# A two-layer graph kernel: the one-hot on GpSimd, the tail in another order, and the rows of graph 0 added by VectorE

## The chip, the cores and the metric

The kernel runs on the 8 cores of one Trainium2 chip. Every core works on two of the 16 graphs and exchanges nothing with the others. The time is that of the slowest core, in microseconds (us). The profile shows one execution, with a span (first to last instruction) and a mean granted TensorE clock for each core.

## What is computed

```python
x = layernorm(x + L0(x, adj))          # x (16, 512, 128), adj (16, 512, 512)
x = layernorm(x + L1(x, adj))
...
# L0: attention with 8 heads of 16, edge bias adj * W_e[h], softmax where adj is not 0
scores = q @ k.T / sqrt(16) + adj * W_e[h]
scores = where(adj != 0, scores, -inf)
out = (softmax(scores) @ v) @ W_o.T
...
# L1: 8 heads, masked = q + k.T + (1 - adj) * -1e9, leaky_relu, softmax
out = sigmoid(concat(attn @ feat_proj) @ fp_w + fp_b + feats)
```

In L1 the factor -1e9 makes the softmax a choice: a node's weight goes to its neighbour with the largest edge. The kernel so replaces L1 by a one-hot matrix (1 where an edge is the largest of its row), which gathers rows of x1, the output of the first layer; a general path (not run on this data) covers other cases. sigmoid(z) is had from tanh(z/2), and the layernorm makes up for its scale.

## The kernel before

Each core holds two graphs (b = 0, 1). Layer 0 runs in 32 steps (`STEPS`), a step for each head, half of the 512 nodes and graph; four steps are a block, so there are 8 blocks, and two blocks (8 heads) complete the rows of one half of one graph. There are four such row groups (`ROWS`, r = 0 to 3). In step s TensorE makes the scores of step s+1 (`scores`) and a quarter of the weighted sums of the block before (`values`, L774), VectorE adds bias and mask (`bias`, L1199, one instruction of 128 x 1024), and ScalarE takes the exponential (L1050). What belongs to a finished row group is laid between: ScalarE copies the sums (`OS`, L1044), TensorE transposes (`outputs_to_rows`, L806), VectorE normalises (`normalise`), TensorE transposes back (`normed_to_columns`, L813), ScalarE copies (`ONT`, L1093), TensorE adds x and multiplies by W_o (`residual`, `project_out`), VectorE takes the statistics (`first_stats`, L1236), GpSimd makes the root and mean (`first_deviations`, L1382 to L1391), and ScalarE (for r = 3 VectorE, L1248) writes x1 (`X`, L1084).

The order on each engine is written out by hand as tests on s. Semaphores with a count join the engines; an engine stops at a wait with all that is queued behind it.

Of the second layer, GpSimd subtracts the row's largest edge from the transposed edges (`below_largest`, L1378, four instructions of 128 x 1024), and ScalarE turns that into the one-hot with a steep Relu (L1076, four instructions). TensorE gathers: for graph 0 four matmul pairs of 512 columns (`gather_both`) in the loop at the steps of `GATHER_AT`, for graph 1 in the tail. ScalarE copies the gathered columns (`GT`, L1102). TensorE then puts x1 plus bias (`XB`, made by GpSimd, L1423) into PSUM by the identity (`rows_in`) and adds the gathered columns times a folded weight (`second_sums`). ScalarE takes tanh (L1106), VectorE adds `XH` = 2 x1 + 1 (also by GpSimd, L1425) and takes statistics (`second_rows`, `second_stats`), GpSimd makes the root (`second_deviations`), and ScalarE (graph 0, L1112) or VectorE (graph 1, `result`, L1278) writes the output, which SyncE stores in three pieces (`PIECES`: graph 0, then the halves of graph 1). VectorE also works out in small instructions (`gaps_reached` to `check_sums`) whether the short cut holds, and TensorE sums that in two tiny matmuls.

Of the kernel before, what the change touches and what calls it, by code (L numbers as in the profile page):

```python
# [15 lines left out]
def gnn_kernel(nc, early, late, folds, adjT, x, adj, fc_w, fc_b, out):  # L16
# [10 lines left out]
    P = 128  # L27
# [9 lines left out]
    STEEP = 1.0e20  # L37
# [19 lines left out]
    SLOTS = STEPS + 16  # L57

    GATHER_AT = (25, 26, 28, 30)

    ONEHOT_AT = (20, 22, 24, 26)

    ctx = ExitStack()
    with ctx:
# [94 lines left out]
        XH = [sb("XH", [P, NT, D])[:], ATM[0][:, N:2 * N].rearrange("p (t d) -> p t d", t=NT)]  # L159
# [78 lines left out]
        less_max = sem("less_max")  # L238
# [416 lines left out]
        def fast_sync(sp):  # L655
# [53 lines left out]
        def fast_tensor(pe):  # L709
# [153 lines left out]
            def rows_in(p, half):  # L863
# [4 lines left out]
                if p == 0:  # L868

                    pe.wait_ge(g_cols, 1)  # L870
                mm(sum_bank[p][:, rows.start * P:rows.stop * P], ident[:], flat3(XB[b][:, rows, :]), True, False)

            def second_sums(p, half):
# [3 lines left out]
                for t in rows:  # L877
                    last = mm(sum_bank[p][:, t * P:(t + 1) * P], GT[:, t * P:(t + 1) * P], wf[:], False, t == rows[-1])
# [22 lines left out]
            for s in range(SLOTS):  # L901
# [59 lines left out]
                for r, (b, half, q) in enumerate(ROWS):  # L961
                    u = HG * q + 6
                    if s == (u + 1 if r < 3 else u - 2):
                        outputs_to_rows(r, 0)
                    if s == u + 1:
                        outputs_to_rows(r, 1)
                    if r == 3 and s == u:
                        rows_in(0, 0)
                    if r == 3 and s == u + 1:
                        second_sums(0, 0)  # L970
                        rows_in(0, 1)
                    if s == (u + 3 if r < 3 else u + 2):
# [3 lines left out]
                    if r == 3 and s == u + 3:
                        second_sums(0, 1)

                        pe.wait_ge(biased, STEPS + 1)
                        for p in (1, 2):  # L980
                            gather(p, PIECES[p][1][0], range(TH_))
                        rows_in(1, PIECES[1][1][0])
# [5 lines left out]
                if s == STEPS + 6:  # L988
                    for p in (1, 2):
                        for j in range(TH_, NT):  # L990
                            gather(p, PIECES[p][1][0], (j,))

                    pe.wait_ge(bad, 1)
                    mm(M_BANK[0][0:B, 0:1], checks[:], ones[:, 0:1]).then_inc(bad_ps, 1)
                    second_sums(1, PIECES[1][1][0])
                    rows_in(2, PIECES[2][1][0])
                    second_sums(2, PIECES[2][1][0])

                    pe.wait_ge(bad_col, 1)
                    mm(M_BANK[0][0:1, P:P + 2 * B + 1], fcol[:], tri[:]).then_inc(order_ps, 1)  # L1000


        def fast_scalar(act):
# [19 lines left out]

            act.wait_ge(consts, CONSTS)
# [10 lines left out]
            for s in range(SLOTS):  # L1035
                if s >= 7 and s % HG == 3 and (s - 7) // HG < len(BLOCKS):
# [7 lines left out]
                    nc.scalar.copy(OS[:, half, g, :], O_BANK[:, (q % 2) * HALF:(q % 2 + 1) * HALF]).then_inc(o_sb, 1)  # L1044
                if s < STEPS:
# [498 lines left out]
```

## Time and profile before

| | us |
|---|---|
| median of 3 runs (lowest, highest) | 97.42 (97.18, 99.12) |
| the profiled execution | 98.04 |
| its span on the slowest core (7) | 96.2 |
| its spans on cores 0 to 7 | 91.0, 92.6, 95.9, 94.2, 91.4, 92.9, 93.2, 96.2 |
| busy on core 7: TensorE, VectorE, ScalarE, GpSimd | 78.6, 68.0, 54.6, 52.8 |

The time of an execution is the slowest core's span and 1.8 us outside it. Seven of the cores run the first 24 steps within 0.6 us of one another and part after them, and core 6 starts its steps 2.1 us later.

### The profile page before, as it was taken

To read this page: it belongs to the slowest core of one execution; us is meant where nothing else is said; L and a number is where in the kernel's file an instruction comes from. 1 tells how busy PE (TensorE), PEld (TensorE's weight loads), DVE (VectorE), ACT (ScalarE), POOL (GpSimd) and SP (SyncE) were. 2 spreads that over 40 slices of the span, in tenths; PEclk is the share of its full clock that TensorE was granted. 3 is DMA by queue.
4 is the path that set the end of the run, shared out by engine and by line. 5 is a ranking of instruction groups with operands and counts; after the bars stand their busy time and mean duration, and the time that the engine had idled before them with its cause. 6 is when DMAs were issued, how large, how long until landed. Compare 5 with 4: busy or idle time off the path is not lost.

```text
span 96.2 us, 1798 instructions; the slowest of 8 cores (91.0 to 96.2 us)
## 1 busy us (share of the span) xinstructions
PE 78.6 (82%) x632; PEld 45.3 (47%) x632; DVE 68.0 (71%) x135; ACT 54.6 (57%) x84; POOL 52.8 (55%) x69
## 2 busy tenths in 40 slices
PE   5698999999879999999997479999999799930000
PEld 5543676456335645655743353443444477720000
DVE  3735799988999999898698407739937477994100
ACT  6025378884766646984559998679664421326000
POOL 6607909988799846939989460504004134367000
PEclk9999999999999999999999966999999999999755
DMA  3979999999996689922000000000000000000350
GB/s 27 326 162 257 328 298 332 247 316 278 345 395 191 145 230 242 114 20 101 15 0 3 0 3 0 7 0 0 0 0 0 0 7 3 0 0 10 80 152 3
DMA packets 7503, 11.16 MB, mean 116 GB/s; under 512 B 440, under 2 KB 4928, under 8 KB 7488
## 3 DMA queue, kind: packets, MB, share of 16 engines
q1 hardware_dynamic: 7488, 10.98, 41.4%
q8 instruction: 7, 0.11, 0.6%
q14 instruction: 8, 0.07, 0.3%
HBM read 8.87 MB, written 2.10 MB: 114 GB/s over the span
## 4 chain that ended last, share of the span: by engine, by line
PE 24%; DMA 21%; POOL 14%; POOLq 9%; issue 9%; ACT 9%; DVE 4%; SPq 1%; DVEq 1%; ACTq 0%
PE shared L607 9%; PE outputs L774 7%; DMA RM<-row_maxima 7%; DMA qk_parts<-SPL 6%; POOL ATM L1360 4%; ACT TE L1050 4%; PE scores L607 4%; DMA early_in<-early 4%; DMA row_maxima<-MXT 4%; POOLq L1385 3%; PE scores L748 3%; POOL RAW L1378 2%; POOL SPL L1370 2%; POOLq L1367 2%; ACT X L1084 2%
## 5 line engine op out<-in xcount | busy, mean ns | idle before, releaser
L1199 DVE SCALAR_TENSOR_TENSOR TE<-ATM,early_in,scores 128x1024 f32<-128x1024 f32 (+1 forms) x31 | 37.8, 1242 | 8.6 <-PE scores L607 7.3
L1050 ACT ACTIVATE TE<-TE 128x1024 f32<-128x1024 f32 (+1 forms) x33 | 33.8, 1031 | 12.5 <-DVE TE L1199 12.1
L1360 POOL TENSOR_TENSOR ATM<-RAW,ZERO 128x1024 f32<-128x1024 f32 x8 | 16.9, 2135 | 9.0 <-DVE ZERO L1180 9.0
L774 PE MATMUL outputs<-TE,V 128*32 128x256 f32 x256 | 20.3, 398 | 0.4 <-ACT TE L1050 0.4
L748 PE MATMUL scores<-QM,KF 32*128 32x256 f32 x128 | 16.8, 400 | 0.7 <-DVE TE L1199 0.6
L748 PEld LDWEIGHTS scores<-QM,KF 32*128 32x128 f32 x128 | 10.4, 184 | 5.8 <-issue 3.0
L1378 POOL TENSOR_TENSOR RAW<-RAW,RM 128x1024 f32<-128x1024 f32 x4 | 9.4, 2370 | 1.6 <-DMA RM<-row_maxima 1.6
L607 PE MATMUL scores<-QK 96*128 96x256 bf16 x64 | 10.3, 285 | 0.0
L774 PEld LDWEIGHTS outputs<-TE,V 128*32 128x32 f32 x256 | 5.4, 109 | 9.3 <-issue 5.6
L1382 POOL TENSOR_SCALAR VAR<-MV 128x2 f32<-128x2 f32 (+1 forms) x7 | 1.5, 213 | 13.3 <-DVE MV L1239 11.2
L607 PEld LDWEIGHTS scores<-QK 96*128 96x128 bf16 x64 | 6.0, 102 | 4.7 <-issue 4.0
L1044 ACT COPY OS<-outputs 128x256 f32<-128x256 f32 x8 | 3.0, 370 | 6.0 <-PE outputs L774 6.0
L1386 POOL TENSOR_TENSOR RS<-VAR,mhalf 128x2 f32<-128x2 f32 (+1 forms) x7 | 5.2, 749 | 1.0
L1213 DVE MAX8 MX<-A 128x8 f32<-128x512 f32 x8 | 5.5, 686 | 0.0
L1423 POOL TENSOR_TENSOR KF<-X,bf 128x256 f32<-128x256 f32 x2 | 1.5, 736 | 5.7 <-ACT X L1084 4.2
L607 PE MATMUL shared<-RAW,X 128*128 128x512 f32 x8 | 4.5, 645 | 0.1
L1076 ACT ACTIVATE RAW<-RAW,ones 128x1024 f32<-128x1024 f32 x4 | 4.5, 1135 | 0.0
L607 PE MATMUL shared<-late_in,ONT 128*128 128x128 f32 x16 | 3.1, 328 | 1.1 <-ACT ONT L1093 1.0
L607 PE MATMUL scores<-RAW,X 128*128 128x256 f32 x16 | 3.9, 386 | 0.0
L607 PE MATMUL scores<-TE 128*128 128x128 f32 x12 | 2.9, 434 | 1.0 <-DVE TE L1500 1.0
L1199 DVE SCALAR_TENSOR_TENSOR TE<-RAW,early_in,scores 128x1024 f32<-128x1024 f32 x2 | 2.6, 1280 | 1.7 <-PE scores L748 1.7
L1180 DVE TENSOR_SCALAR ZERO<-RAW 128x1024 bf16<-128x1024 f32 x4 | 3.7, 932 | 0.0
(140 smaller groups left out, 110.5 us busy)
## 6 DMA issues: line engine op xcount, KB each, us to landing
RAW<-adjT SPq DMA_DIRECT2D x4, 512.0 KB, 10.3
A<-adj SPq DMA_DIRECT2D x2, 1024.0 KB, 15.3
QK<-qk_parts SPq DMA_DIRECT2D x4, 384.0 KB, 5.5
fold_in<-folds SPq DMA_DIRECT2D x2, 512.0 KB, 14.8
qk_parts<-SPL SPq DMA_DIRECT2D x2, 384.0 KB, 4.9
late_in<-late SPq DMA_DIRECT2D x1, 597.0 KB, 9.6
XR<-x SPq DMA_DIRECT2D x2, 256.0 KB, 14.9
qk_parts<-SPL SPq DMA_DIRECT2D x2, 256.0 KB, 5.3
```

What stands on the lines that cost most here:

```text
L607: return nc.tensor.matmul(o, l, r, start=start, stop=stop)
L748: last = nc.tensor.matmul(o, KF[at:at + 32, j * P:(j + 1) * P], QM[G * turned + g][at:at + 32, columns(half)], start=k >= PLAIN, stop=True ...
L774: last = nc.tensor.matmul(o[32 * c:32 * c + 32, :], V[b][:, j, HEADS[g * HG + c], :], TE[(HG * q + c) % RING][:, j * HALF:(j + 1) * HALF], ...
L1044: nc.scalar.copy(OS[:, half, g, :], O_BANK[:, (q % 2) * HALF:(q % 2 + 1) * HALF]).then_inc(o_sb, 1)
L1050: nc.scalar.activation(TE[s % RING][:, e * n:(e + 1) * n], TE[s % RING][:, e * n:(e + 1) * n], ACT.Exp).then_inc(exped, 1)
L1076: nc.scalar.activation(RAW[b][:, half, :], RAW[b][:, half, :], ACT.Relu, bias=ones[:, 0:1], scale=STEEP).then_inc(onehot, 1)
L1180: nc.vector.tensor_scalar(ZERO[b][:, half, :], RAW[b][:, half, :], 0.0, -BIG, ALU.is_equal, ALU.mult).then_inc(zeros, 1)
L1199: nc.vector.scalar_tensor_tensor(TE[k % RING][:, e * n:(e + 1) * n], edges, we[:, h:h + 1], S_PS[k % 2][:].rearrange("p e n -> p (e n)")[: ...
L1213: nc.vector.max(MX[:, b, t, :], A[b][:, t, :]).then_inc(maxed, 1)
L1360: G_.tensor_tensor(ATM[b][:, at:at + NT * HALF], RAW[b][:, half, :], ZERO[b][:, half, :], (ALU.add, ALU.subtract)[sign]).then_inc(masked_p ...
L1378: G_.tensor_tensor(e, e, RM[b][:, columns(half)].rearrange("p (o n) -> p o n", o=1).to_broadcast([P, NT, HALF]), ALU.subtract).then_inc(le ...
L1386: last = G_.tensor_tensor(RS[:, layer, tiles_], VAR[:, layer, tiles_], mhalf[:, 0:tiles_.stop - tiles_.start], ALU.pow)
```

## The change

- GpSimd makes the one-hot in whole: after each subtraction it waits for it (drain) and compares with 0 in a second instruction. ScalarE has none of the four Relus left.
- ScalarE's writes of x1 move in its order (steps 20, 27, 33 for 19, 27, 35), and its ONT copies go ahead of the exponential of their step.
- XH is gone; VectorE computes 2 x1 + tanh in one instruction with two tensors and a factor. The constant 1 drops out in the layernorm.
- For graph 0 TensorE's `rows_in` is gone. VectorE adds XB to the sums out of PSUM and writes to SBUF, and ScalarE's tanh reads that.
- TensorE's work after the last scores stands in one block behind the last `values`; the last gather for graph 0 and the third `project_out` change places.
- VectorE adds the small constant to the variances of the last pieces itself, and GpSimd has one instruction there. The checks move between the other steps. Output of graph 0 is stored first.
- Two of VectorE's `zero_edges` and the four `largest` of graph 1 come one step later.

```diff
-    GATHER_AT = (25, 26, 28, 30)
-
-    ONEHOT_AT = (20, 22, 24, 26)
+    GATHER_AT = (25, 26, 28, 31)
+    STATS_AT = (17, 25, 31)
+    X1_AT = (20, 27, 33)
+    PROJECT_AT = (15, 23, 30)
...
-            for p in (1, 0, 2):
+            for p in range(len(PIECES)):
...
-                    last = mm(sum_bank[p][:, t * P:(t + 1) * P], GT[:, t * P:(t + 1) * P], wf[:], False, t == rows[-1])
+                    last = mm(sum_bank[p][:, t * P:(t + 1) * P], GT[:, t * P:(t + 1) * P], wf[:], p == 0,
+                              p == 0 or t == rows[-1])
...
+                if s == STEPS - 2:
+                    values(q, (j + 1,))
+                if s == STEPS + 3:
+                    outputs_to_rows(3, 0)
+                    outputs_to_rows(3, 1)
+                    second_sums(0, 0)
+                    second_sums(0, 1)
+                    normed_to_columns(3)
+                    bank_for_y(3)
+                    residual(3)
+                    project_out(3)
+                    pe.wait_ge(biased, STEPS + 1)
+                    for p in (1, 2):
+                        gather(p, PIECES[p][1][0], range(TH_))
+                    rows_in(1, PIECES[1][1][0])
+                    for p in (1, 2):
+                        for j in range(TH_, NT):
+                            gather(p, PIECES[p][1][0], (j,))
...
-                    nc.scalar.activation(RAW[b][:, half, :], RAW[b][:, half, :], ACT.Relu, bias=ones[:, 0:1],
-                                         scale=STEEP).then_inc(onehot, 1)
...
+            act.wait_ge(z_rows, 1)
+            nc.scalar.activation(flat3(TH[0]), flat3(TH[0]), ACT.Tanh, scale=0.5).then_inc(z_tanh, 1)
+            gathered_columns(1)
+            gathered_columns(2)
+            tanh_of(1)
+            tanh_of(2)
...
+                if r == 3:
+                    dve.drain()
+                    last = nc.vector.tensor_scalar(VAR[:, 0, tiles_of(half)], MV[:, 0, tiles_of(half), 1], EPS, None, ALU.add)
...
-                nc.vector.tensor_tensor(flat3(U[b][:, rows, :]), flat3(TH[b][:, rows, :]), flat3(XH[b][:, rows, :]),
-                                        ALU.add).then_inc(u_sb, 1)
+                nc.vector.scalar_tensor_tensor(flat3(U[b][:, rows, :]), flat3(X1[b][:, rows, :]), 2.0,
+                                               flat3(TH[b][:, rows, :]), ALU.mult, ALU.add).then_inc(u_sb, 1)
...
-                if s == 7:
+                if s == 8:
                     zero_edges(1, 0)
-                if s == 13:
+                if s == 14:
                     zero_edges(1, 1)
...
+            first_stats(3)
+            dve.wait_ge(z_ps, 1)
+            dve.wait_ge(x1_bf, 2)
+            nc.vector.tensor_tensor(flat3(TH[0]), sum_bank[0], flat3(XB[0]), ALU.add).then_inc(z_rows, 1)
+            first_rows(3)
+            second_rows(0)
+            second_stats(0)
+            check_sums(dve)
+            for p in (1, 2):
+                second_rows(p)
+                second_stats(p)
...
                 G_.tensor_tensor(e, e, RM[b][:, columns(half)].rearrange("p (o n) -> p o n", o=1).to_broadcast([P, NT, HALF]),
-                                 ALU.subtract).then_inc(less_max, 1)
+                                 ALU.subtract)
+                pool.drain()
+                G_.tensor_scalar(RAW[b][:, half, :], RAW[b][:, half, :], 0.0, 1.0, ALU.is_ge, ALU.mult).then_inc(onehot, 1)
...
-            below_largest(0, 0)
-            below_largest(0, 1)
+            largest_edges(0, 0)
             first_deviations(0)
-            below_largest(1, 0)
-            below_largest(1, 1)
+            largest_edges(0, 1)
+            largest_edges(1, 0)
+            largest_edges(1, 1)
```

ScalarE from the exponential of step 19 to the copy for the second row group (step 22); RAW is the one-hot, X_0 is x1 of graph 0, ONT the copy. Before:

```order
L1050 ACTIVATE TE<-TE 128x1024 [waits biased]
L1084 ACTIVATE X_0<-shared,NM,RS 128x128 [waits y_rs]
L1084 ACTIVATE X_0<-shared,NM,RS 128x128
L1050 ACTIVATE TE<-TE 128x1024 [waits biased]
L1076 ACTIVATE RAW<-RAW,ones 128x1024 [waits less_max]
L1050 ACTIVATE TE<-TE 128x1024 [waits biased]
L1069 ACTIVATE fcsq,sq<-shared 128x256 [waits cleared_sq,fold_ps]
L1070 ACTIVATE fcsq,sq<-shared 32x8
L1071 COPY wf<-shared 128x128
L1050 ACTIVATE TE<-TE 128x1024 [waits biased]
L1076 ACTIVATE RAW<-RAW,ones 128x1024 [waits less_max]
L1093 COPY ONT<-shared 128x256 [waits y_ps,on_cols]
```

The same piece of the changed kernel:

```order
L1072 ACTIVATE TE<-TE 128x1024 [waits biased] x2
L1100 ACTIVATE X_0<-shared,NM,RS 128x128 [waits y_rs]
L1100 ACTIVATE X_0<-shared,NM,RS 128x128
L1072 ACTIVATE TE<-TE 128x1024 [waits biased]
L1091 ACTIVATE fcsq,sq<-shared 128x256 [waits cleared_sq,fold_ps]
L1092 ACTIVATE fcsq,sq<-shared 32x8
L1093 COPY wf<-shared 128x128
L1066 COPY ONT<-shared 128x256 [waits y_ps,on_cols]
```

Both Relus are gone, x1 comes an exponential later, and ONT stands ahead of the exponential of step 22 where it stood behind that and a Relu.

GpSimd from the first subtraction of the largest edge (RAW<-RAW,RM) to the root for the second row group. Before:

```order
L1378 TENSOR_TENSOR RAW<-RAW,RM 128x1024 [waits biased,max_rows0]
L1378 TENSOR_TENSOR RAW<-RAW,RM 128x1024
L1382 TENSOR_SCALAR VAR<-MV 128x2 [waits y_mv]
L1384 TENSOR_SCALAR NM<-MV 128x2
L1386 TENSOR_TENSOR RS<-VAR,mhalf 128x2
L1391 TENSOR_TENSOR NM<-NM,RS 128x2
L1378 TENSOR_TENSOR RAW<-RAW,RM 128x1024 [waits biased,max_rows1]
L1378 TENSOR_TENSOR RAW<-RAW,RM 128x1024
L1423 TENSOR_TENSOR KF<-X_0,bf 128x256 [waits norm_sb,x1_sb]
L1425 TENSOR_SCALAR XH<-X_0 128x256
L1443 TENSOR_TENSOR root<-total,phalf 128x1
L1382 TENSOR_SCALAR VAR<-MV 128x2 [waits y_mv]
```

The same piece of the changed kernel, from the root for the first row group on:

```order
L1398 TENSOR_TENSOR RS<-VAR,mhalf 128x2
L1403 TENSOR_TENSOR NM<-NM,RS 128x2
L1388 TENSOR_TENSOR RAW<-RAW,RM 128x1024
L1391 TENSOR_SCALAR RAW<-RAW 128x1024
L1388 TENSOR_TENSOR RAW<-RAW,RM 128x1024 [waits biased,max_rows1]
L1391 TENSOR_SCALAR RAW<-RAW 128x1024
L1388 TENSOR_TENSOR RAW<-RAW,RM 128x1024
L1391 TENSOR_SCALAR RAW<-RAW 128x1024
L1435 TENSOR_TENSOR KF<-X_0,bf 128x256 [waits norm_sb,x1_sb]
L1453 TENSOR_TENSOR root<-total,phalf 128x1
L1395 TENSOR_SCALAR VAR<-MV 128x2 [waits y_mv]
```

Three of the four subtractions now stand behind the first root, and all four, each with its comparison, ahead of the second.

VectorE in the tail of the changed kernel, from the last statistics of the first layer (ST<-shared) to those of the last piece; QM holds the sums and tanh of graph 0, ATM those of graph 1:

```order
L1240 BN_STATS ST<-shared 128x6 [waits y_ps]
L1240 BN_STATS ST<-shared 128x6
L1243 BN_AGGR MV<-ST 128x2 x2
L1246 TENSOR_SCALAR VAR<-MV 128x2
L1344 TENSOR_TENSOR QM<-shared,KF 128x512 [waits x1_bf,z_ps]
L1255 TENSOR_SCALAR X_1<-shared,MV,RS 128x128 [waits y_rs]
L1255 TENSOR_SCALAR X_1<-shared,MV,RS 128x128
L1267 SCALAR_TENSOR_TENSOR QM<-X_0,QM 128x512 [waits x1_sb,z_tanh]
L1275 BN_STATS ST<-QM 128x6 [waits u_sb]
L1275 BN_STATS ST<-QM 128x6 x3
L1278 BN_AGGR MV<-ST 128x2 x4
L1174 TENSOR_REDUCE fine<-sums_ok 128x2
```

The sum out of PSUM (L1344) is new and stands ahead of x1's last rows; the check (L1174) has moved behind the statistics of graph 0.

## Rows read from the trace of the kernel before

**Rows 1.** The list of cores: span and mean granted TensorE clock.

```profile
core 6: 93.2 us, clock 0.971
core 7: 96.2 us, clock 0.950
```

**Rows 2.** The chain of waits of core 7: start, us, engine, what is written, line.

```profile
42.80 2.37 POOL RAW L1378
45.18 2.33 POOLq L1385
...
49.27 0.56 ACT X L1084 x2
...
66.13 1.12 PE shared L607 x2
...
88.71 0.60 DVE QM L1278 x2
```

**Rows 3.** The timeline of core 7, steps 22 to 25: idle time before, and its releaser, in brackets.

```profile
53.79 0.46 PE L607 MATMUL shared<-FBT,ones 128*128 128x128 f32 x2 [1.59 <-ACT wf L1071]
...
54.51 1.13 ACT L1076 ACTIVATE RAW<-RAW,ones 128x1024 f32<-128x1024 f32 x1
...
55.55 0.34 ACT L1093 COPY ONT<-shared 128x256 f32<-128x256 f32 x1
...
55.95 1.22 PE L607 MATMUL shared<-late_in,ONT 128*128 128x128 f32 x4 [1.04 <-ACT ONT L1093]
...
58.18 1.28 DVE L1199 SCALAR_TENSOR_TENSOR TE<-ATM,early_in,scores 128x1024 f32<-128x1024 f32 x1 [3.41 <-PE scores L607]
```

**Rows 4.** Busy time and granted clock (third figure from the right), core 7, then 5.

```profile
54.70:58.70 4.00, 2.96 (x17) 1.61 (x16) 0.59 (x2) 4.00 (x6) 1.64 (x3) 0.65 0.00 2
54.70:58.70 4.00, 2.93 (x29) 1.55 (x29) 1.69 (x3) 4.00 (x6) 1.64 (x3) 1.00 0.00 2
```

**Rows 5.** Groups of GpSimd's instructions on core 7: shape, count, busy us, mean ns.

```profile
L1423 POOL TENSOR_TENSOR KF<-X,bf 128x256 f32<-128x256 f32 x2 | 1.5, 736 | 5.7 <-ACT X L1084 4.2 <-DVE bf L1318 1.4
...
L1368 POOL TENSOR_SCALAR SPL<-RES 128x512 bf16<-128x512 f32 x2 | 1.2, 622 | 0.3 <-issue 0.3
...
L1425 POOL TENSOR_SCALAR XH<-X 128x256 f32<-128x256 f32 x2 | 0.8, 406 | 0.0
...
L1443 POOL TENSOR_TENSOR root<-total,phalf 128x1 f32<-128x1 f32 x1 | 0.6, 567 | 0.0
```

**Rows 6.** The timeline of GpSimd on core 6.

```profile
39.10 4.24 POOL L1360 TENSOR_TENSOR ATM<-RAW,ZERO 128x1024 f32<-128x1024 f32 x2 [2.11 <-DVE ZERO L1180]
43.30 4.70 POOL L1378 TENSOR_TENSOR RAW<-RAW,RM 128x1024 f32<-128x1024 f32 x2
```

**Rows 7.** The timeline of core 7, steps 26 to 31.

```profile
60.23 1.13 PE L607 MATMUL shared<-RAW,X 128*128 128x512 f32 x2
...
61.19 0.60 PE L607 MATMUL scores<-QK 96*128 96x256 bf16 x4
...
61.72 0.64 PE L774 MATMUL outputs<-TE,V 128*32 128x256 f32 x8
...
65.28 0.80 ACT L1084 ACTIVATE X<-shared,NM,RS 128x128 f32<-128x128 f32 x2
...
69.04 1.40 DVE L1199 SCALAR_TENSOR_TENSOR TE<-ATM,early_in,scores 128x512 f32<-128x512 f32 x2
```

**Rows 8.** The timeline of core 7 in the tail.

```profile
75.56 0.37 ACT L1044 COPY OS<-outputs 128x256 f32<-128x256 f32 x1 [2.33 <-PE outputs L774]
...
78.73 0.50 DVE L1236 BATCH_NORM_STATS2 ST<-shared 128x6 f32<-128x128 f32 x2 [0.24 <-PE shared L607]
...
79.97 0.70 POOL L1386 TENSOR_TENSOR RS<-VAR,mhalf 128x2 f32<-128x2 f32 x1
```

**Rows 9.** The timeline of SyncE's stores of the output, core 7, then core 6.

```profile
88.33 3.50 SPq L703 DMA_DIRECT2D out<-QM  x3
87.46 2.18 SPq L703 DMA_DIRECT2D out<-QM  x3
```

More of the change, by code:

```diff
@@ L36, in gnn_kernel @@
     BIG = 1.0e30
-    STEEP = 1.0e20
     EPS = 1e-5
@@ L900, in fast_tensor @@
             scores(0)
-            for s in range(SLOTS):
+            for s in range(STEPS + HG):
                 q, j = divmod(s - HG, HG)
@@ L960, in fast_tensor @@
                         nc.tensor.transpose(M_BANK[2][0:NT, 0:P], MX[:, b, :, 0], ident[:]).then_inc(max_ps, 1)
-                for r, (b, half, q) in enumerate(ROWS):
+                for r, (b, half, q) in enumerate(ROWS[:3]):
                     u = HG * q + 6
-                    if s == (u + 1 if r < 3 else u - 2):
+                    if s == u + 1:
                         outputs_to_rows(r, 0)
-                    if s == u + 1:
                         outputs_to_rows(r, 1)
[L967 to L972, printed above, removed]
+                    if s == u + 3:
                         normed_to_columns(r)
-                    if s == (u + 5 if r < 3 else u + 3):
+                    if s == PROJECT_AT[r]:
+                        bank_for_y(r)
+                        residual(r)
                         project_out(r)
[L976 to L982, printed above, removed]
                 if s == GATHER_AT[0]:
@@ L1044, in fast_scalar @@
                     nc.scalar.copy(OS[:, half, g, :], O_BANK[:, (q % 2) * HALF:(q % 2 + 1) * HALF]).then_inc(o_sb, 1)
+                for r, (b, half, q) in enumerate(ROWS):
+                    if s == HG * q + (10 if r < 3 else 8):
+                        act.wait_ge(on_cols, r + 1)
+                        if r:
+                            act.wait_ge(y_ps, r)
+                        nc.scalar.copy(ONT[:], on_bank).then_inc(on_sb, 1)
                 if s < STEPS:
@@ L1270, in second_stats @@
                     last = nc.vector.bn_aggr(MV[:, 1 + b, t, :], ST[:, 1 + b, t, :])
+                if p:
+                    dve.drain()
+                    last = nc.vector.tensor_scalar(VAR[:, 1 + b, rows], MV[:, 1 + b, rows, 1], 4 * EPS, None, ALU.add)
                 last.then_inc(u_mv, 1)
@@ L1297, in fast_vector @@
             keep_queries(1)
-            for s in range(SLOTS):
-                if s < STEPS:
-                    bias(s)
+            for s in range(STEPS):
+                bias(s)
                 if s == 2:
                     zero_edges(0, 1)
-                if s == 7:
+                if s == 8:
                     zero_edges(1, 0)
-                if s == 13:
+                if s == 14:
                     zero_edges(1, 1)
@@ new lines, in fast_vector @@
+            gaps_needed(dve)
+            normalise(3, range(G))
+            gaps_met(dve)
+            weights_and_sums(dve)
+            first_stats(3)
[9 more added lines that the diff above has]
+                second_stats(p)
```

135 lines of the change are left out of this document (48 added, 87 removed).

## The prediction, before the changed kernel ran

> **What bounds the kernel now.** I read the list of cores first. The time is that of core 7; core 6 is 3 us shorter although it starts its steps 2.1 us late [rows 1]. So what is lost on core 7 after that start is not lost everywhere, and the changed kernel's slowest core may be another one. Both have to be worked out.
>
> The chain of waits of core 7 says where its time goes. It does not stay on one engine. It comes out of GpSimd (the subtraction of the largest edge, then the first root), goes to ScalarE's x1, through ScalarE's queue to TensorE, and from there alternates until the last rows [rows 2]. The timeline shows the worst place: at 54.51 ScalarE runs a Relu, behind it the copy ONT, and TensorE, which is in order, stands 1.04 us at the projection that needs ONT, with the scores of step 25 queued behind it. VectorE is idle for 3.41 us until they come [rows 3]. The same idle stretch costs more than itself on core 7: its clock is granted at 0.65 of full speed on average in the four microseconds around it (the lower of its two levels, 1.2 GHz, after 2.4), while core 5, with nearly the same busy time, keeps 1.00 [rows 4]. TensorE's matmuls from 55.95 take twice their normal time.
>
> From step 25 to 31 TensorE is full: scores 0.53 us, values 0.57 (the rows give 0.60 and 0.64, which overlap the next by some 0.07), a gather for graph 0 1.05 [rows 7]. At 66.13 the third gather starts right behind ScalarE's second x1 [rows 2, 7].
>
> **The middle, core 7.** The four Relus leave ScalarE: 4 x 1.13 us [rows 3]. ONT then no longer waits for an exponential and a Relu. The second x1 group needs GpSimd's second root, and this is now late. Its price is one instruction which the trace does not have at this size: a comparison, one tensor, 128 x 1024. The same form takes 0.406 us for 256 columns and, to bf16, 0.622 for 512 [rows 5], so 0.22 per 256 columns and an estimate of 1.06 us for 1024. Upper bound: the two-tensor subtraction of that size, 2.37 [rows 2]. Lower bound: 0.88, the slope of those two rows alone. I take 1.06, being the same kind. The drain between the pair is put at 0.15 and the next start at 0.05.
>
> The Trainium skill (GPSIMD Engine Reference, Elementwise, side-by-side cycle accounting) puts GpSimd at about 2.6 cycles per element against VectorE's one; that would be an estimate of 2.2 us for the comparison, and the sum would be that of rival 1. The subtraction's row agrees with it; the one-tensor rows [rows 5] do not.
>
> GpSimd on core 7 can start at 42.80 as before, since the largest edges land then [rows 2]. Ahead of the second root's end stand four pairs of 2.37 + 0.15 + 1.06 + 0.05 = 3.63, so 14.5; twice the root, 1.75 each (from 47.51 to x1 at 49.27 [rows 2]), so 3.5; XB 0.74 and the small root 0.57 [rows 5]; XH (0.41) is gone. 42.80 + 19.3 = 62.1. x1 takes 0.80, so the third gather starts at 62.9, against 66.13: **3.2 us earlier**. The first x1 is no obstacle: its root is ready at 42.80 + 3.63 + 1.75 = 48.2, ScalarE comes to it behind the exponential of step 20 at about 49, then exponential, squares, wf, and ONT by 51.8. TensorE's wait for wf ends at 51.6 where it ended at 53.8 [rows 3]; scores of step 25 go out at 54.1, VectorE takes them at 54.8 for 58.18. TensorE needs 6.0 us from there to the scores of step 28 and would reach the third gather at 62.3, so GpSimd is last by 0.6 us. VectorE's last bias ended 4.31 us after the third gather began (69.04 + 1.40 - 66.13) and does so again: 67.2 for 70.44.
>
> **The tail, core 7.** TensorE from the third gather (the pieces are those of step 25 to 31 [rows 7] and of the chain of waits behind them): 1.05 + scores 0.53 + values 0.57 + transposes 0.37 + scores 0.53 + values 1.14 + third projection 1.07 + fourth gather 1.05 + values 2.28 = 8.6, so 71.5. The projection is now ahead of the last values, so x1 (0.80) is ready early and goes ahead of OS on ScalarE: OS starts at 71.5 for 75.56 [rows 8]. Then: OS 0.37, transposes 0.3, the second sums of graph 0 1.07 (VectorE's normalising, 0.7, lies under them), transposes back 0.37, ONT 0.4 (residual under it), projection 0.7: 74.8. The statistics before began at 78.73, now at 74.8: 3.9 earlier, of which 3.2 came from the middle. The gain of 0.7 is the moved projection and the `rows_in` of graph 0 (2 x 0.6) less the sums that now all stand ahead.
>
> Statistics to root: 0.8, plus 0.2 for the variance on VectorE, less GpSimd's 0.19 and a hand-over: root's start at 75.8 for 79.97 [rows 8]. VectorE's new sum of 512 columns out of PSUM has no row; bounds are 0.68 (its SBUF addition of that size) and 0.75 (a PSUM source in the same form as its query copy). It lies under GpSimd's root, 0.70, and costs 0 to 0.05. If the root were faster it would cost all. x1 ends at 77.3, the gathers at 79.1, the last sums at 80.5.
>
> VectorE is last now: graph 0's rows, statistics and aggregation 2.0 to 79.3; the check 1.25 to 80.55 (it stands ahead of the next rows, which could start at 80.1: 0.45 lost, and TensorE's tiny matmul is no longer waited for); two pieces of 1.4 to 83.35; results 0.6 + 0.1 + 0.6 with the flag copies: 84.75. Before, it ended at 88.71 + 0.60 = 89.31 [rows 2]. The tail from the last bias is 17.6 us for 18.9: **1.3 us shorter**.
>
> **Stores.** SyncE's three issues ended at 91.83 on core 7, 2.5 us after VectorE, and 4.3 before the end of its span; on core 6 at 89.64, 1.2 after VectorE and 3.6 before the end [rows 9, 1]. The big piece is issued second before, in the way of the third. Now it is issued first, 1.3 us or more ahead. Core 7 then ends at 84.75 + 0.5 + 4.3 = 89.6; with its old drain, 91.6.
>
> **Core 6.** Its GpSimd starts the subtraction straight behind the masks of graph 1, which wait for VectorE's `zero_edges` [rows 6]. That comes one step later, 1.3 to 1.4 us: 44.7 for 43.30. So 44.7 + 19.3 + 0.8 = 64.8 for the third gather, last bias 69.1 (against 69.5), end of VectorE 86.7, stores 1.2 and 3.6: **91.5**. On core 7 the same delay is hidden under the landing of the maxima. Moving `zero_edges` and `largest` costs nothing else: the steps there wait for scores, not for VectorE.
>
> **Sum.** The slowest span goes from 96.2 to 91.5. With the 1.8 outside it the execution takes 93.3, against 98.04 of its own kind; the median of the runs before is 97.42, 0.6 less, and I leave the forecast at **93.3**, since unseen hand-overs add rather than take.
>
> **Rivals.**
>
> 1. *GpSimd is the bound and gives all back.* If the comparison costs up to the subtraction's 2.37, four of them put up to 5.2 us on the path of the second root, all of it felt, since GpSimd is already last. Core 6 ends at up to 96.7, so up to 98.5; the case begins at 1.6 us a piece, with 95.5. For it: the subtraction's row. Against: both one-tensor rows. 0.12. The rule of the Trainium skill (GPSIMD Engine Reference) quoted above lies in this case, near 98.
> 2. *Slower.* The same place, but the comparison costs more than the subtraction, as nothing in the trace excludes for this operation: from 2.6 us each the kernel is 2% slower than the median, at 3.0 it takes 91.5 + 4 x 1.94 + 1.8 = 101. 0.05.
> 3. *Only part arrives.* The tail gives nothing (VectorE has the check, the sum and the variances, and any one of them on the path costs 0.5 to 1), or TensorE's 0.6 us in front of the third gather throws the clock down as on core 7 before, 1.2 us [rows 4], or the stores stay slow, 2.0. One of these: 94.5 to 95.4. 0.20.
>
> **Chances.** The forecast, 91.3 to 94.5: 0.63. A change of 2% is about what a measurement of this kernel can tell. Faster by over 2% is below 95.5: 0.63 + 0.20 = 0.83; within: 0.12; slower: 0.05. The range, 91.3 to 97.6, holds the forecast, rival 3 and the most of rival 1, up to 2.15 us for the comparison; its bound of 2.37 gives 98.5, and 1 in 10 or less lies above the range.
>
> **What the new profile would show.** GpSimd's comparison near 1.06; no idle above 1.5 us on VectorE near step 25; scores of step 25 taken near 54.8; the third gather waiting for x1 and that for GpSimd; statistics of the last row group near 74.8; VectorE's end near 84.8; core 6 slowest if it starts late again. I am wrong if the comparison costs over 1.5 us, if the last bias is not earlier on core 7, or if the tail from the last bias is longer than 18.9.

## The result, and the profile after

The changed kernel takes **108.67 us** (median of 10, 107.84 to 111.13) against 97.73 (median of 10, 97.18 to 103.38): the ratio is **1.112, 95% interval 1.107 to 1.117**. Forecast were 93.3, in a range of 91.3 to 97.6. The changed kernel is 11% slower, and the prediction was wrong in sign. Ratios leave out slow executions (one half of the cores slower as a whole, or over 1.5% above the fastest), while the medians take all.

The list of cores, after (span, mean granted TensorE clock; see [rows 1]):

```profile
core 0: 109.3 us, clock 0.861
...
core 4: 105.6 us, clock 0.903
...
core 7: 107.6 us, clock 0.824
```

Where a core starts does not settle where it ends: cores 0 and 4 start their first bias within 0.1 us of one another and have spans that differ by 3.7 us, at different clocks. There is a part that all cores pay and a part that only some pay.

**What all pay.** These are the groups of GpSimd's instructions on core 7 (count, busy us, mean ns), which answer to [rows 5]:

```profile
L1391 POOL TENSOR_SCALAR RAW<-RAW 128x1024 f32<-128x1024 f32 x4 | 14.5, 3636 | 0.6 <-issue 0.6
L1388 POOL TENSOR_TENSOR RAW<-RAW,RM 128x1024 f32<-128x1024 f32 x4 | 9.5, 2372 | 0.0
...
L1378 POOL TENSOR_SCALAR SPL<-RES 128x512 bf16<-128x512 f32 x2 | 1.2, 622 | 0.3 <-issue 0.3
```

The comparison takes 3.64 us, not 1.06. The one-tensor instruction with two arithmetic operations (L1378) still takes 0.62 for 512 columns. The chain of waits of core 7 (start, us), which answers to [rows 2], now lies on GpSimd, and the timeline shows who stands behind it:

```profile
48.46 2.32 POOL RAW L1388
50.94 3.64 POOL RAW L1391
...
75.41 0.53 POOL root L1453
...
78.05 0.46 ACT X L1100
```

```profile
61.19 0.36 ACT L1066 COPY ONT<-shared 128x256 f32<-128x256 f32 x1
...
63.89 1.28 DVE L1203 SCALAR_TENSOR_TENSOR TE<-ATM,early_in,scores 128x1024 f32<-128x1024 f32 x1
...
77.70 0.81 ACT L1100 ACTIVATE X<-shared,NM,RS 128x128 f32<-128x128 f32 x2 [7.09 <-POOL NM L1403]
...
78.56 2.07 PE L606 MATMUL shared<-RAW,X 128*128 128x512 f32 x2 [7.26 <-ACT X L1100]
...
81.63 1.28 DVE L1203 SCALAR_TENSOR_TENSOR TE<-ATM,early_in,scores 128x1024 f32<-128x1024 f32 x1 [8.46 <-PE scores L606]
```

The stall at step 25 is gone as forecast: VectorE takes that step's scores at 63.89 with only 0.12 us of idle time ahead, for 3.41 [rows 3]. Core 7 is late there for another reason, told below; on the four cores that keep their clock the idle time is 1.18 us. Further on, TensorE waits 7.26 us for the second x1, ScalarE 7.09 for GpSimd's root, and VectorE 8.46 for the scores. On the cores that keep their clock TensorE comes to this wait sooner, and it is 9.8 us long. When the gather comes it takes 2.07 us for 1.13 [rows 7]: the clock is at half.

**What some pay.** Two rows of busy time by stretch, 30 to 40 us (PE, PEld, DVE, ACT, POOL, then the clock, third from the right), core 4 and then core 7:

```profile
30.00:40.00 10.00, 9.83 (x93) 5.61 (x95) 9.90 (x14) 6.48 (x8) 8.56 (x6) 1.00 0.76 180
```

```profile
30.00:40.00 10.00, 10.00 (x53) 5.06 (x52) 6.35 (x9) 4.14 (x6) 6.89 (x6) 0.50 0.80 180
```

Core 7 has half the clock (1.2 GHz for 2.4) from about 29 to 49 us and does 53 matmuls where core 4 does 93. In this execution cores 0, 1, 5 and 7 fall, and over the 14 executions 40 of 112 spans have a mean clock under 0.88, with at least one in each. In the profiled execution of the kernel before no core fell so early. It is not immune: of its 32 executions measured beside the experiments, one (105.94 us) has two cores with mean clocks of 0.850 and 0.877. The timeline of core 7 just ahead of it, after, and then before:

```profile
26.39 1.28 DVE L1203 SCALAR_TENSOR_TENSOR TE<-ATM,early_in,scores 128x1024 f32<-128x1024 f32 x1 [2.11 <-PE scores L747]
27.59 0.69 DVE L1184 TENSOR_SCALAR ZERO<-RAW 128x1024 bf16<-128x1024 f32 x1
...
27.73 1.13 PE L747 MATMUL scores<-QM,KF 32*128 32x256 f32 x8 [1.01 <-DVE TE L1203]
...
30.10 2.08 PE L747 MATMUL scores<-QM,KF 32*128 32x256 f32 x8
```

```profile
24.13 1.66 DVE L1180 TENSOR_SCALAR ZERO<-RAW 128x1024 bf16<-128x1024 f32 x1
...
27.24 1.13 PE L748 MATMUL scores<-QM,KF 32*128 32x256 f32 x8 [0.59 <-DVE TE L1199]
```

`zero_edges(1, 0)` used to fill VectorE's wait for the scores of step 8. It now stands behind that bias, so the wait is empty (2.11 us) and what follows is late: TensorE's wait ahead of the scores of step 10 grows from 0.59 to 1.01 us, and 2.4 us later the same matmuls take 2.08 us for 1.13.

**The tail**, core 7, which answers to [rows 8, 9]:

```profile
89.14 0.37 ACT L1058 COPY OS<-outputs 128x256 f32<-128x256 f32 x1
...
92.63 0.50 DVE L1240 BATCH_NORM_STATS2 ST<-shared 128x6 f32<-128x128 f32 x2 [0.55 <-PE shared L606]
...
93.63 0.69 DVE L1344 TENSOR_TENSOR QM<-shared,KF 128x512 f32<-128x512 f32 x1
93.77 0.70 POOL L1398 TENSOR_TENSOR RS<-VAR,mhalf 128x2 f32<-128x2 f32 x1 [3.72 <-DVE VAR L1246]
...
100.83 1.85 SPq L702 DMA_DIRECT2D out<-QM  x3
```

The last bias ends at 83.66 + 1.40 = 85.06. The statistics start 7.57 us later (7.6 forecast) and VectorE ends 17.2 us later (17.6 forecast, 18.9 before). The new sum out of PSUM takes 0.69 beside a root of 0.70.

### The profile page after: what moved, and what is told of

Same layout as the page of the kernel before. It is cut to its first block, busy times and chain, and to the rows that moved or that the text cites. A ratio compares the mean times of both kernels' runs of the same rounds, so it can differ in the third digit from the quotient of the medians.

```text
span 109.3 us, 1784 instructions; the slowest of 8 cores (102.9 to 109.3 us)
## 1 busy us (share of the span) xinstructions
PE 89.4 (82%) x628; PEld 49.5 (45%) x628; DVE 67.3 (62%) x137; ACT 50.7 (46%) x80; POOL 65.7 (60%) x66
## 4 chain that ended last, share of the span: by engine, by line
POOL 29%; issue 24%; POOLq 22%; PE 11%; DMA 4%; DVE 3%; ACT 2%; DVEq 1%; ACTq 0%
POOLq L1390 11%; POOL RAW L1391 10%; POOL ATM L1370 8%; PE shared L606 4%; POOLq L1415 4%; DMA early_in<-early 4%; PE scores L747 3%; PE scores L606 3%; POOL RAW L1388 2%; POOL SPL L1380 2%; POOLq L1402 2%; POOLq L1377 2%; POOL FBT L1411 2%; POOL RS L1398 1%; POOLq L1379 1%
## 5 line engine op out<-in xcount | busy, mean ns | idle before, releaser
L1370 POOL TENSOR_TENSOR ATM<-RAW,ZERO 128x1024 f32<-128x1024 f32 x8 | 16.9, 2131 | 19.1 <-DVE ZERO L1184 19.1
L773 PE MATMUL outputs<-TE,V 128*32 128x256 f32 x256 | 22.7, 450 | 0.4 <-ACT TE L1072 0.4
L747 PE MATMUL scores<-QM,KF 32*128 32x256 f32 x128 | 21.7, 486 | 1.2 <-DVE TE L1203 1.0
L747 PEld LDWEIGHTS scores<-QM,KF 32*128 32x128 f32 x128 | 12.9, 226 | 8.4 <-issue 3.6
L1391 POOL TENSOR_SCALAR RAW<-RAW 128x1024 f32<-128x1024 f32 x4 | 14.5, 3636 | 0.6 <-issue 0.6
L606 PE MATMUL shared<-RAW,X 128*128 128x512 f32 x8 | 5.4, 756 | 7.4 <-ACT X L1100 7.4
L1398 POOL TENSOR_TENSOR RS<-VAR,mhalf 128x2 f32<-128x2 f32 (+1 forms) x7 | 5.4, 778 | 5.2 <-DVE VAR L1246 3.7
L1100 ACT ACTIVATE X<-shared,NM,RS 128x128 f32<-128x128 f32 x6 | 2.4, 452 | 8.4 <-POOL NM L1403 8.4
L1395 POOL TENSOR_SCALAR VAR<-MV 128x2 f32<-128x2 f32 (+1 forms) x4 | 0.8, 193 | 8.3 <-DVE MV L1243 7.3
L606 PE MATMUL shared<-early_in 128*64 128x512 f32 (+2 forms) x8 | 4.8, 974 | 0.6 <-DMA early_in<-early 0.6
L606 PEld LDWEIGHTS shared<-RAW,X 128*128 128x128 f32 x8 | 1.4, 220 | 8.7 <-ACT X L1100 7.9
L1066 ACT COPY ONT<-shared 128x256 f32<-128x256 f32 x4 | 1.5, 369 | 6.9 <-PE shared L809 6.9
```

The costliest lines, as they stand in the source:

```text
L606: return nc.tensor.matmul(o, l, r, start=start, stop=stop)
L747: last = nc.tensor.matmul(o, KF[at:at + 32, j * P:(j + 1) * P], QM[G * turned + g][at:at + 32, columns(half)], start=k >= PLAIN, stop=True ...
L773: last = nc.tensor.matmul(o[32 * c:32 * c + 32, :], V[b][:, j, HEADS[g * HG + c], :], TE[(HG * q + c) % RING][:, j * HALF:(j + 1) * HALF], ...
L1370: G_.tensor_tensor(ATM[b][:, at:at + NT * HALF], RAW[b][:, half, :], ZERO[b][:, half, :], (ALU.add, ALU.subtract)[sign]).then_inc(masked_p ...
L1391: G_.tensor_scalar(RAW[b][:, half, :], RAW[b][:, half, :], 0.0, 1.0, ALU.is_ge, ALU.mult).then_inc(onehot, 1)
L1398: last = G_.tensor_tensor(RS[:, layer, tiles_], VAR[:, layer, tiles_], mhalf[:, 0:tiles_.stop - tiles_.start], ALU.pow)
```

## The experiments

In the table, "middle" is the time from the start of the first bias to the end of the last on a core, and "tail" from there to VectorE's last result, both from the profiled executions. Where cores fall into two groups, both stand there. Ratios are to the kernel before on the same chip, with their 95% interval; where there is none, the time of the kernel before on that chip is given. Chips differ, so rows are best compared by their ratios.

| kernel | middle | tail | time | ratio |
|---|---|---|---|---|
| before | 57.6 to 60.6 | 18.87 | | 1 |
| changed | 69.6 to 70.2; 73.7 to 75.2 | 17.2 to 17.8 | 108.67 | 1.112 |
| 1 Relus back | 58.6; 67.6 to 67.7 | 17.19 | 102.53 | 1.066 (1.055, 1.077) |
| 2 old places | 67.2 to 68.4 | 17.2 to 17.9 | 103.70 | 1.079 (1.071, 1.088) |
| 3 before, places moved | 61.2 to 62.3; 65.4 to 67.0 | 18.87 | 104.40 | before 96.09 |
| 4 before, one place moved | 58.6; 67.0 | 18.87 | 104.46 | before 95.80 |
| 5 as 3, wait at step 10 filled | 61.1 to 62.6 | 18.87 | 99.56 | 1.043 (1.035, 1.051) |
| 6 changed, wait at step 10 filled | 69.6 to 70.2 | 17.2 to 17.9 | 106.58 | before 96.91 |
| 7 before, comparison alone | 66.45 | 18.87 | 105.00 | 1.095 (1.082, 1.108) |
| 8 as 2, 14 matmuls in the wait | 67.3 to 68.8 | 17.3 to 19.1 | 104.07 | 1.076 (1.067, 1.084) |
| 9 as 2, 20 matmuls in the wait | 65.8 to 66.6 | 17.19 | 101.19 | 1.057 (1.052, 1.063) |
| 10 Relus and old places | 57.88 | 17.19 | **92.98** | **0.973** (0.966, 0.981) |
| 11 as 10, rows by TensorE | 57.88 | 17.75 | 94.54 | 0.975 (0.968, 0.982) |

**1. The Relus back.**

```diff
+                if s in ONEHOT_AT:
+                    b, half = divmod(ONEHOT_AT.index(s), 2)
+                    act.wait_ge(less_max, 2 * b + half + 1)
+                    nc.scalar.activation(RAW[b][:, half, :], RAW[b][:, half, :], ACT.Relu, bias=ones[:, 0:1],
+                                         scale=STEEP).then_inc(onehot, 1)
...
-                                 ALU.subtract)
-                pool.drain()
-                G_.tensor_scalar(RAW[b][:, half, :], RAW[b][:, half, :], 0.0, 1.0, ALU.is_ge, ALU.mult).then_inc(onehot, 1)
+                                 ALU.subtract).then_inc(less_max, 1)
```

> The changed kernel with the one-hot made as before: GpSimd subtracts only, and ScalarE has its four Relus back at steps 20, 22, 24 and 26. All else of the change stays. Theory A (the comparison's 3.64 us on GpSimd is the loss): GpSimd's second root comes 4 x 3.8 = 15 us earlier, so the wait on it goes to nothing, TensorE has no idle stretch of 8 us ahead of the third gather, and what is left is before with the shorter tail: 96 to 97.5. Theory B (the moved zero_edges and largest throw the clock down from 30 us on some cores, worth 3 to 5 us by themselves): 99 to 102, with half clock from about 30 us on some cores. Rival D (the new order of the tail costs by itself): the tail from the last bias is over 18.9 us with the clock up.

102.53 us. The list of cores shows two groups, and nothing between:

```profile
core 1: 91.3 us, clock 0.968
core 2: 99.7 us, clock 0.867
```

The cores that keep their clock have spans of 90.8 to 92.4 us. Those that fall lose 67.6 - 58.6 = **9.0 us**. Theory B had the right mechanism; its 3 to 5 us is half the size in this kernel.

**2. The old places of `zero_edges` and `largest`**, comparison kept.

```diff
-                if s == 8:
+                if s == 7:
                     zero_edges(1, 0)
-                if s == 14:
+                if s == 13:
                     zero_edges(1, 1)
-                if s in (10, 11, 12, 13):
-                    largest(1, s - 10)
+                if s in (9, 10, 11, 12):
+                    largest(1, s - 9)
```

> The changed kernel with zero_edges of graph 1 back at steps 7 and 13 and largest of graph 1 back at steps 9 to 12. Theory B: no core has the half clock from about 30 us, all cores reach step 16 within 1 us of 42.7, GpSimd starts its first subtraction near 43 to 46 on all, and the slowest core is 3 to 5 us shorter: 103.5 to 105.5. Rival: the early drop of the clock has another cause (the second half of the change), it stays on some cores, and the time stays at 108 to 109. In both cases the comparison still takes 3.6 us and the half clock behind the third gather stays.

103.70, as theory B has it, with no core at half clock ahead of the wait. TensorE's wait is now seen by itself, core 0:

```profile
71.89 2.07 PE L606 MATMUL shared<-RAW,X 128*128 128x512 f32 x2 [9.74 <-ACT X L1100]
```

**3 and 4. The moved pieces alone, in the kernel before.** The diff of experiment 2 the other way round; and then its first pair of lines only.

> The kernel before with nothing changed but the places of zero_edges and largest of graph 1, one step later (8 and 14; 10 to 13). Theory B: TensorE waits longer at the scores of step 10, the granted clock falls to half from about 30 us on some cores, and the time is 100 to 103. Rival: the places cost nothing by themselves, or their loss is made up since steps 10 to 16 have slack: 97.2 to 98.5, with no core at half clock before 50 us.

> The kernel before with only the first moved piece: zero_edges(1, 0) at step 8 for 7; the other zero_edges and the four largest stay. Theory B names this piece (TensorE's idle time at the scores of step 10): half clock from about 30 us on some cores, 102 to 105 as with all moved. Rival: the pieces behind it do it, and this gives 96 to 97.

104.40 and 104.46: one `zero_edges`, 0.7 to 1.7 us of VectorE's work and one step later, costs over 8 us. Experiment 3, 30 to 40 us, core 0 and then core 1:

```profile
30.00:40.00 10.00, 10.00 (x61) 4.85 (x53) 7.26 (x10) 4.64 (x6) 7.83 (x6) 0.55 0.85 177
```

```profile
30.00:40.00 10.00, 10.00 (x100) 5.38 (x99) 9.90 (x13) 6.64 (x10) 7.71 (x7) 1.00 0.95 181
```

The program and the waits are the same, and one core falls and the other does not. Over the executions 18 of 32 spans in experiment 3 and 23 of 48 in experiment 4 have a mean clock under 0.88, and they are not the same cores each time. The first piece is enough for the early fall. The other pieces cost as well, in the order of the kernel before: the two cores of experiment 3 that miss the early fall have one near 57 us and a middle of 61.2 and 62.3, while the five such cores of experiment 4 have none there and 58.6.

**5 and 6. TensorE's wait at step 10 filled.** In the kernel of experiment 3, and in the changed kernel, two matmuls whose result nothing reads go into the wait ahead of the scores of step 10.

```diff
+                if s == 8:
+                    pe.wait_ge(k_high, 1)
+                    mm(M_BANK[1][:, 0:HALF], wqT, xT[0][:, 0:HALF])
+                    mm(M_BANK[1][:, HALF:N], wqT, xT[0][:, HALF:N])
```

> The kernel before with all of zero_edges and largest moved as in the change, and TensorE given two matmuls of 128 x 256 (0.35 to 0.45 us each, into a bank that nothing reads) at the end of step 8, in the idle time of about 1.0 us ahead of the scores of step 10. Theory B in its narrow form (the idle time of TensorE there is what lets the clock fall): no core at half clock before 50 us, and 96 to 98. Rival (something other than TensorE's idle time lets it fall, or the idle time elsewhere): half clock from about 30 us on some cores, 102 to 105.

> The changed kernel in full, and TensorE given the same two matmuls of 128 x 256 at the end of step 8, in its idle time ahead of the scores of step 10. If that idle time lets the clock fall early in the changed kernel as it did in the kernel before with the moved pieces: no core at half clock before 60 us, every core near those of the changed kernel that did not drop (spans 101 to 104), and 103.5 to 105.5 for 108.7. Rival: the early drop stays on some cores and so do the 108 to 109.

Experiment 5, core 2, the timeline and a stretch, and then two cores of experiment 6, those with the lowest clock and the longest span:

```profile
26.39 1.13 PE L607 MATMUL shared<-early_in 128*128 128x256 f32 x4
...
27.48 1.13 PE L748 MATMUL scores<-QM,KF 32*128 32x256 f32 x8
```

```profile
30.00:40.00 10.00, 10.00 (x100) 5.38 (x97) 9.90 (x14) 6.54 (x10) 7.70 (x7) 1.00 0.86 184
```

```profile
core 1: 102.7 us, clock 0.902
...
core 5: 104.7 us, clock 0.914
```

TensorE is given 1.1 us of work, and the early fall is on no core: of 32 spans in each experiment the lowest mean clock is 0.924 and 0.902, while without the work 18 of 32 and 40 of 112 are under 0.88. Work that nothing reads takes 4.8 us off the kernel of experiment 3. `zero_edges` still comes late in both, so the cause is TensorE's idle time and not the later data. The Trainium skill (TensorE: Matmul & The Clock Gate, HAM oscillation) likewise ties a fall to TensorE's waits and advises an order of work that keeps it busy. These two runs agree, but the waits of its example are several times as long as the 1.01 us that was enough here. Both times are above what I expected. In experiment 5 all eight cores have the fall near 57 us that three had before and that comes with the other moved pieces (experiments 3 and 4), and step 25 comes 48.1 to 48.9 us after the first bias, for 45.8 to 47.3 on the cores of the kernel before that are without it. In experiment 6 the middle is that of the changed kernel's undropped cores, 5.0 us less than that of its dropped ones, but the time is only 2.1 less (104.77 to 107.17).

**7. The comparison alone, in the kernel before.**

> The kernel before with the one-hot alone by GpSimd: the comparison of 3.64 us behind each subtraction, no Relus on ScalarE; GpSimd keeps its order of before (both subtractions of graph 0, then the first root, then graph 1) and all else is as before. Theory A: the second root comes near 72, the third gather near 73 for 66, and with the half clock behind TensorE's idle stretch the time is 103 to 106. Rival: the order of the new tail carries a good part of the loss, and this is under 101.

105.00. The second root's end is at 71.2 and the gather follows, core 5:

```profile
70.48 0.71 POOL L1381 TENSOR_TENSOR RS<-VAR,mhalf 128x2 f32<-128x2 f32 x1
...
72.42 1.12 PE L606 MATMUL shared<-RAW,X 128*128 128x512 f32 x2 [1.26 <-ACT X L1077]
```

So the comparison is enough to make the kernel slower, in either order of the tail. The time is in the range that I gave, but not by the path that I gave: no core falls behind this wait (the gather takes 1.12), and all eight are at half clock for 7 to 10 us from 54 to 58 us on instead.

**8 and 9. The wait for the root filled.** As experiment 2, and TensorE has 14 or 20 matmuls in its wait ahead of the third gather, into a bank that the next scores overwrite.

```diff
+                if s == GATHER_AT[2]:
+                    pe.wait_ge(biased, s + 1)
+                    for _ in range(14):
+                        mm(S_PS[s % 2][:, 0, 0:HALF], wqT, xT[0][:, 0:HALF])
```

> The changed kernel with the old places of zero_edges and largest (103.7), and TensorE given 14 matmuls of 128 x 256 (about 7.4 us in all, their result is overwritten) in its idle time of 9.8 us ahead of the third gather. The wait for GpSimd's second root stays as it is. If the half clock behind that wait has its cause in TensorE's idle time, the clock stays up behind 66 us, the third gather takes 1.1 us for 2.1, and the time is 3 to 5 us less: 98.5 to 100.5. If the clock falls all the same, 103 to 104.5. What stays over the 93.0 of the version with Relus is then the wait alone, 6 to 7 us.

> As the kernel kept busy with 14 matmuls, but with 20 of them (0.45 us each by its trace, 9.0 us in all) in the 9.8 us of TensorE's wait, so that some 0.8 us of it stay. With 14 a wait of 3.5 us was left, the half clock came 5 us later for 3.4 to 10 us, and the time was not less. If the half clock behind the wait costs time by itself: it does not come, the last bias is 2 us earlier than with the old places alone (at 66 us after the first bias for 68.0), and the time is 101 to 102.3. If it comes all the same, or costs nothing: 103.4 to 104.4.

Core 0 of experiment 8 and then of 9, the gather and the stretch 72 to 80 us:

```profile
71.48 2.07 PE L606 MATMUL shared<-RAW,X 128*128 128x512 f32 x2 [3.47 <-ACT X L1105]
```

```profile
72.00:80.00 8.00, 8.00 (x40) 3.42 (x39) 2.69 (x3) 3.82 (x7) 0.24 (x1) 0.50 0.00 0
```

```profile
71.77 1.12 PE L606 MATMUL shared<-RAW,X 128*128 128x512 f32 x2 [0.89 <-ACT X L1105]
```

```profile
72.00:80.00 8.00, 7.88 (x78) 3.85 (x77) 5.11 (x25) 5.55 (x10) 1.84 (x5) 1.00 0.01 2
```

With 14 matmuls 3.5 us of the wait stay, the half clock comes later and on core 0 runs on into the tail, and nothing is won: my expectation of 98.5 to 100.5 missed. With 20 it is gone, the gather takes 1.12 and the tail 17.19 on all cores: 101.19, 2.5 us less than experiment 2, or 2.1 by the ratios. The wait itself stays, 8.2 us above experiment 10.

**10. The Relus and the old places**, with the new tail, ONT ahead of the exponential, and the addition out of PSUM (the diffs of 1 and 2 together).

> The changed kernel with both suspected parts undone: the one-hot by ScalarE's four Relus, and zero_edges and largest of graph 1 at their old places. The new tail, ONT ahead of the exponential and VectorE's addition out of PSUM stay. If the two parts are all that costs: all cores look like the undropped cores of the first experiment (spans of 91 to 92.5), 93 to 94.5, or 2 to 3 us faster than before. If the tail costs by itself or the clock falls again: 96 or more.

**92.98 us, 2.7% faster than before** (1.9 to 3.4%), the best of all. That this is near the forecast of 93.3 confirms nothing: the one-hot is back on ScalarE, the kernel before took 95.80 on this chip, and the forecast was 0.958 of its time. The fastest and the slowest core:

```profile
core 4: 88.9 us, clock 0.966
core 5: 91.0 us, clock 0.970
```

**11. The rows of graph 0 by TensorE**, as before the change, in the kernel of experiment 10: `rows_in(0, 0)` and `rows_in(0, 1)` stand ahead of their `second_sums`, ScalarE's tanh reads PSUM, VectorE's addition is gone.

> The best version so far (Relus on ScalarE, old places, new tail: 93.0 us) with the rows of graph 0 added by TensorE in PSUM as in the kernel before, and no addition by VectorE; ScalarE's tanh reads PSUM. My working put two matmuls of 0.6 us on TensorE's path, and VectorE's sum under GpSimd's root at 0 to 0.05: 93.5 to 94.3. Rival: VectorE is the last engine of the tail and its 0.7 us addition is on the path while TensorE's matmuls are hidden: 92.0 to 92.6. Third: no difference that can be told, 92.7 to 93.3.

Timeline of core 7, two of the matmuls that are back, and the statistics:

```profile
71.90 0.60 PE L609 MATMUL shared<-KF,ident 128*128 128x256 f32 x2
...
75.25 0.50 DVE L1250 BATCH_NORM_STATS2 ST<-shared 128x6 f32<-128x128 f32 x2 [1.11 <-PE shared L609]
```

The statistics start 8.09 us after the last bias, for 7.53 in experiment 10, and all eight tails are 0.56 us longer. Adding on VectorE is worth that much by the trace; the two ratios (0.973 and 0.975) can't tell it.

**What a comparison costs.** Two kernels with the instruction behind each subtraction in another form.

> The changed kernel with the four instructions behind the subtractions each in another form, all of 128 x 1024 float32 in place: the comparison alone with no second operation; times 1 plus 0; times 1e30 plus 1; times 1e30, then the larger of that and -1. This changes the gathered rows of the second layer. If the operation sets the price: the comparison stays near 3.6 us (or half of that if the second operation counts), times and plus take 1.0 to 1.1, and the maximum tells whether it is the comparison alone. If the size sets it, all four take 3.6. The time of the kernel says little here.

> The changed kernel with the four instructions behind the subtractions in other sizes and forms, which changes the gathered rows of the second layer: the comparison in four pieces of 256 columns; a piece of 512 as times and plus and one of 512 as comparison; plus 1 and then the comparison with 0 as second operation; the larger of the number and 0, plus 0. If the price goes by elements: four pieces of 0.95 to 1.0 us, the pieces of 512 at 0.6 and 1.85. If the comparison is dear as first operation only, the third takes 1.0 to 1.9; else 2.8 to 3.7. The larger-of as first operation: 3.6 as the comparison.

The groups of GpSimd's instructions. In the first, L1393 is the comparison alone, L1395 times 1 plus 0, L1397 times 1e30 plus 1, L1399 times and larger-of:

```profile
L1399 POOL TENSOR_SCALAR RAW<-RAW 128x1024 f32<-128x1024 f32 x1 | 3.6, 3644 | 0.2 <-issue 0.2
L1393 POOL TENSOR_SCALAR RAW<-RAW 128x1024 f32<-128x1024 f32 x1 | 2.8, 2789 | 0.2 <-issue 0.2
...
L1397 POOL TENSOR_SCALAR RAW<-RAW 128x1024 f32<-128x1024 f32 x1 | 1.0, 1046 | 0.2 <-issue 0.2
L1395 POOL TENSOR_SCALAR RAW<-RAW 128x1024 f32<-128x1024 f32 x1 | 1.0, 1045 | 0.2 <-issue 0.2
```

In the second, L1401 is plus and then comparison, L1403 larger-of and then plus, L1399 the comparison with times 1 of 512 columns, L1393 the same of 256, L1398 times and plus of 512:

```profile
L1401 POOL TENSOR_SCALAR RAW<-RAW 128x1024 f32<-128x1024 f32 x1 | 3.6, 3647 | 0.2 <-issue 0.2
L1403 POOL TENSOR_SCALAR RAW<-RAW 128x1024 f32<-128x1024 f32 x1 | 3.6, 3635 | 0.2 <-issue 0.2
...
L1399 POOL TENSOR_SCALAR RAW<-RAW 128x512 f32<-128x512 f32 x1 | 1.9, 1937 | 0.0
L1393 POOL TENSOR_SCALAR RAW<-RAW 128x256 f32<-128x256 f32 x1 | 1.1, 1088 | 0.2 <-issue 0.2
...
L1398 POOL TENSOR_SCALAR RAW<-RAW 128x512 f32<-128x512 f32 x1 | 0.6, 618 | 0.2 <-issue 0.2
```

The operation makes it dear, not the size. Times and plus take 1.05 us at 1024 columns, which is my 1.06. A comparison or a larger-of, as first or as second operation, makes the pair 3.64. A comparison alone is 2.79, neither of the two prices that I had expected for it. The Trainium skill (GPSIMD Engine Reference, Engine selection) calls one-input work on GpSimd "roughly line-rate" beside VectorE: the arithmetic rows (1.05) can be read so, the comparison rows (2.79 and 3.64) can't.

## Why the prediction was wrong, step by step

- **The comparison, put at 1.06 us (bounds 0.88 and 2.37): 3.64.** This is the step that failed. I took the price of a comparison from rows of arithmetic in the same instruction form, and the upper bound from the subtraction. The mechanism stood: on core 7 GpSimd starts at 48.41 and x1 ends at 78.51, 30.1 us, where my sum had 19.3 + 0.8 = 20.1; four times the missing 2.58 is 10.3. Put into the sum it gives 91.5 + 10.3 + 1.8 = 103.6; the other 5 us go with the two losses of clock below (5.5 points). The 2.2 us of rival 1, with 98, was nearer and short too. Rival 2 named the place and gave 101 at 3.0 us, with a chance of 0.05.
- **TensorE's wait and its clock.** The sum moved the later steps by the wait and left their durations alone. The half clock behind the wait costs 2.1 to 2.5 us more (experiment 9). I had seen this very effect [rows 4] and used it only as a part of rival 3.
- **"Moving `zero_edges` and `largest` costs nothing else."** This failed too. I looked for who waits for VectorE and found nobody; I did not ask what the moved piece had been filling. GpSimd's start on core 6 came at 45.59 for the 44.7 forecast, and on some cores the clock falls for about 20 us. In the changed kernel that is up to 5.0 us on a core that falls (75.2 for 70.2), since a part lies under TensorE's wait for GpSimd (7.3 us there, 9.8 on the others); with the Relus it is 9.0. By ratios it adds 3.3 points (1.079 to 1.112).
- **Step 25 taken at 54.8** (45.0 us after the first bias of core 7): 44.3 to 44.8 in experiments 2 and 10. Right where the places are the old ones; 46.2 in the changed kernel on cores that keep their clock.
- **The last bias at 67.2** (57.4 after the first): 57.88 in experiment 10, which has the Relus. On core 7 that is 2.7 us earlier than before, and the fall near 57 us is gone; cores 0, 4 and 6 had 57.6 before and gain nothing there. The one-hot on GpSimd was not needed for it.
- **The tail 1.3 us shorter, statistics at 7.6.** Right: 1.7 shorter at full clock, statistics at 7.53. The new sum out of PSUM lies under the root (0.69 beside 0.70), as said; the matmuls that it replaces were worth 0.56, for 2 x 0.6 in my working.
- **The stores.** Right for the issues, which end 0.4 us after VectorE on core 7 (0.5 forecast, 2.5 before); the span ends 4.9 after that, for 4.3.

By ratios the parts add up so: all else of the change, with the 1.7 us of the tail in it, takes 2.7 points off (experiment 10); the comparison's wait adds 8.4 (9 against 10); the half clock behind it 2.2 (2 against 9); the moved pieces 3.3.

**Left open:** why some cores fall and others don't under the same program and the same waits (which of them do changes from execution to execution), why the other moved pieces bring the later fall near 57 us in the order of the kernel before, and why the time of experiment 6 is less improved than its middle.

## What to carry to other kernels

Price an instruction by its operation, not by its form: a row for the same shape with another operation is no upper bound, and a new operation on a path without slack wants one measurement first. When a piece is moved, ask what wait it has been filling as well as who waits for it; if TensorE's wait behind it grows, the clock can fall, and the price is many times the piece (here 9.0 us for a piece of 0.7 to 1.7). After a long forecast wait on TensorE (here 6 to 10 us), price what follows at half clock as well.

## What the runs showed of the hardware

- GpSimd, one tensor of 128 x 1024 float32: two arithmetic operations 1.05 us, a comparison alone 2.79, a comparison or larger-of with an arithmetic operation 3.64, in either order. The comparison with times 1 goes by size: 1.06 to 1.09, 1.94 and 3.64 us at 256, 512 and 1024 columns.
- The same scores on core 7 took 1.13 us and, with the half clock, 2.08. A growth of TensorE's wait from 0.59 to 1.01 us at one place was followed by 17 to 20.5 us of it on a third to six tenths of the cores, and two matmuls that nothing reads, put into that wait, prevented it on all.
- VectorE's `zero_edges` took 1.66 us at 24.13 before, while GpSimd was working, and 0.69 at 27.59 after, when GpSimd waited for it. It is so on all cores of the seven profiled kernels with the old places (1.62 to 1.66, with a two-tensor instruction of GpSimd beside its first 1.1 us), and 0.68 to 0.69 wherever GpSimd stands still. The Trainium skill (Advanced Engine Details and Errata, VectorE Performance Modes) says that VectorE's second SBUF port is shared with GpSimd, which would explain it; no run here took the one engine away to show it.
